# State space step: where ScalarE scales the output weights and makes the weights' high parts, ahead of or behind the second half's exponential

## The chip, the core and the metric

The kernel runs on one core of a Trainium2 chip. The metric is the device time of one execution in microseconds; the median of three runs is given. The engines are TensorE (PE; its weight loads are listed apart as PEld), VectorE (DVE), ScalarE (ACT), GpSimd (POOL) and SyncE (SP), which issues the transfers. Each engine works through its own queue in order, and they wait for one another by semaphores.

## The reference

Two decoder layers run over 8 sequences of 128 tokens with 512 features: attention, linear cross attention, LoRA feed-forward, then a Mamba2 state space layer, cross attention and a routed LoRA layer, each with a residual and a layer norm behind it. The change touches the state space layer alone. Cut to what matters:

```python
proj = hidden_states @ in_proj_w.T                 # 512 -> gate 8192, xBC 10240, dt 128
gate, xBC, dt = jnp.split(proj, [INTER, INTER + CONV_DIM], axis=-1)
xBC = silu(causal_depthwise_conv(xBC, conv_w, K=4) + conv_b)
x, Bm, Cm = jnp.split(xBC, [INTER, INTER + NG * SS], axis=-1)
dt = clip(softplus(dt + dt_bias), 0.001, 100.0)
cs = cumsum(dt * -arange(1, NH + 1))               # per head, over the 128 tokens
Lmat = where(tri, exp(cs[l] - cs[s]), 0)           # per head
Y = einsum((C @ B^T) * Lmat, x * dt) + x * D       # 128 heads of 64, 8 groups for B and C
yg = Y * silu(gate)
out = yg * rsqrt(mean(yg**2 over a group of 1024) + EPS) * norm_w
return out @ out_proj_w.T
```

All sequences are as long as one chunk of the scan, so no state is carried on.

## The kernel before, in words

The function `state_space` works on features in 64 chunks of 128 (two heads each); 8 chunks make a group, with its own B and C. The 1024 tokens (8 sequences) are two halves of 512 columns. Products with weights are split in three (`split_products`, L222): high by high, low by high, high by low, where the high part is the value rounded to a narrower type by ScalarE (`high`, L1169) and the low part the rest, which GpSimd makes by a subtraction (`low`, L1122, and L1138 for the output weights).

Each engine has its own `step(g, k, ch, n, i)` for chunk n (place ch in group g, buffer i = n mod 2). `run` calls it in a loop of pairs, the last two pairs written out, and a `tail` behind each group.

TensorE, per step: differences of the cumulated decays for the first half (L1545), transposes of `xs` of the first half into a y bank (L1537), the x product of chunk n+1 for the first half, then transposes, differences and x product of the second half, the two gate products of chunk n+1, and the state products of both halves (L1570). The first x product of a step waits for `wi_lo`, GpSimd's low part of chunk n+1's weights (`m_wil`).

VectorE, per half: clamp of the differences (`hold`, L1399), the scaled x (`m_xdt`, L1384), the mask (L1390: exponential times C·B, both in SBUF), three taps of the convolution of chunk n+1 (L1304). At the step's end it adds the skip term to the state product of each half (`m_yg`, L1409), which frees the y banks.

GpSimd: the low part of the output weights of chunk n (`m_wol`, behind ScalarE's `wo_hi`), the low part of the input weights of chunk n+2 (`m_wil`, behind `wi_hi`), then for each half y times gate (L1149), its square (L1152) and the running sum (L1155).

ScalarE: for each half the exponential (L1241) and the first tap of chunk n+1 (L1176); scaling of the output weights by the norm's weights (`m_raw_out`, L1247), their high part (`m_woh`), the high part of chunk n+2's input weights (`m_wih`); then the SiLUs of x (`m_xs`, L1182) and of the gate (L1260). Exponential and SiLU take a table load each, so there are two per step. SyncE loads chunk n+4's input weights when `m_wil` of chunk n+2 is made and chunk n+2's output weights when `m_wol` of chunk n is made; ahead of both it waits for the second clamp, to load the decays of chunk n+1.

Of the kernel before, what the change touches and what calls it, by code (L numbers as in the profile page):

```python
# [10 lines left out]
ACT = mybir.ActivationFunctionType  # L11
# [61 lines left out]
def at(i, n=1):  # L73

    return slice(i, i + n) if isinstance(i, int) else bass.ds(i, n)


def carry(eng):

    eng.nop(nofuse=True)  # L80
# [823 lines left out]
C_TAP, C_BIAS, C_D, C_NORM, C_N = 0, 4, 5, 6, 7  # L904


def state_space(nc, c, t, res, norm, parts, w_dt, dt_bias, w_chunks, w_out, w_bc, chunk_params, bc_params):
# [11 lines left out]
    with ExitStack() as s:  # L919
        def sb(name, shape, dtype=F32):  # L920
            return s.enter_context(nc.sbuf_tensor("m_" + name, shape, dtype))

        def sem(name):
            return c.enter_context(nc.semaphore("m_" + name))
# [4 lines left out]
        raw_in = [sb(f"raw_in{i}", [P, KT, 2 * P]) for i in range(2)]  # L929
        raw_out = [sb(f"raw_out{i}", [P, D]) for i in range(2)]  # L930
        raw_bc = sb("raw_bc", [P, KT, 2 * P])
        wih = [sb(f"wih{i}", [P, KT, 2 * P], F32R) for i in range(2)]
        wil = [sb(f"wil{i}", [P, KT, 2 * P], F32R) for i in range(2)]
        woh, wol = sb("woh", [P, CG, D], F32R), sb("wol", [P, CG, D], F32R)
# [45 lines left out]
        raw_in_sem = [sem("raw_in0"), sem("raw_in1")]  # L980
        raw_out_sem = [sem("raw_out0"), sem("raw_out1")]
        raw_bc_sem, bc_hi, bc_lo, bc_ready = (sem(n) for n in ("raw_bc", "bc_hi", "bc_lo", "bc_ready"))
        wi_hi, wi_lo, wo_hi, wo_lo = (sem(n) for n in ("wi_hi", "wi_lo", "wo_hi", "wo_lo"))
# [13 lines left out]
        def x_place(g, ch, half):  # L997

            return ring_x, g * 18 + ch * 2 + half + 6, g * 20 + ch * 2 + half + 6

        def gate_use(g, ch, half):
            return g * 18 + ch * 2 + half + 2
# [30 lines left out]
        def left(n, ahead):  # L1033

            return not isinstance(n, int) or n + ahead < CHUNKS

        def col(n, k):
            return par[:, bass.ds(n * C_N + k, 1)] if not isinstance(n, int) else par[:, n * C_N + k:n * C_N + k + 1]
# [5 lines left out]
        with nc.Block() as block:  # L1044
# [122 lines left out]
            def _(act):  # L1167
                def high(dst, src, done, scale=1.0):
                    nc.scalar.activation(dst, src, ACT.Copy, scale=scale).then_inc(done, 1)  # L1169

                def tap(place, half, w, bias):

                    ring, use, _ = place
                    bank = ring.to_read(act, use, half)
                    carry(act)
                    nc.scalar.activation(conv[:, half], bank[:, :], ACT.Identity, scale=w, bias=bias)\  # L1176
                        .then_inc(tapped, 1)

                def silu(place, dst, half, done):
                    ring, use, _ = place  # L1180
                    ring.wait_taken(act, use)
                    nc.scalar.activation(dst, conv[:, half], ACT.Silu).then_inc(done, 1)  # L1182
# [53 lines left out]
                project(0, 0, 4, 1)  # L1236

                def step(g, k, ch, n, i):
                    for half in range(2):
                        ring_d.wait_taken(act, n * 2 + half)  # L1240
                        nc.scalar.activation(decay[:, half], decay[:, half], ACT.Exp).then_inc(decayed, 1)  # L1241
                        if left(n, 1):
                            act.wait_ge(xs_ready, n * 2 + half + 1)
                            tap(x_place(g, ch, half), half, col(n + 1, C_TAP + 3), col(n + 1, C_BIAS))
                    act.wait_ge(raw_out_sem[i], (g * 4 + k) * 16 + 16)
                    carry(act)
                    nc.scalar.activation(raw_out[i][:, :], raw_out[i][:, :], ACT.Copy, scale=col(n, C_NORM)).then_inc(wo_hi, 1)  # L1247
                    act.wait_ge(wo_hi, n * 2 + 1)
                    carry(act)
                    high(woh[:, at(ch), :].rearrange("p a n -> p (a n)"), raw_out[i][:, :], wo_hi)  # L1250
                    if left(n, 2):
                        act.wait_ge(raw_in_sem[i], (g * 4 + k) * 16 + 32)
                        high(wih[i][:, :, :], raw_in[i][:, :, :], wi_hi)
                    if left(n, 1):
                        for half in range(2):
                            silu(x_place(g, ch, half), xs[:, 1 - i, half], half, xs_ready)
                        for half in range(2):
                            bank = ring_g.to_read(act, gate_use(g, ch, half), half)
                            act.wait_ge(summed, n * 2 + half + 1)
                            nc.scalar.activation(gate[:, 1 - i, half], bank[:, :], ACT.Silu).then_inc(ring_g.freed, 1)  # L1260

                def tail(g, more):
# [26 lines left out]
                    if more:  # L1289
                        act.wait_ge(bc_ready, g * 4 + 8)  # L1290
                        ring_y.to_read(act, y_use(g, 0, OUT + B - 1))

                run(act, step, tail, lambda g: split_bc(g + 1))

            @block.vector
# [987 lines left out]
```

## Time and profile before

| | us |
|---|---|
| median of 3 runs (lowest, highest) | 2388.34 (2387.05, 2392.07) |
| profiled execution, its time | 2388.33 |
| profiled execution, its span | 2386.6 |
| TensorE busy | 2231.8 (94%) |
| VectorE busy | 1570.7 (66%) |
| ScalarE busy | 1180.7 (49%) |
| GpSimd busy | 824.5 (35%) |
| mean granted clock of TensorE, share of full speed | 0.972 |

The span runs from the first to the last instruction of the program; the profiled execution's own time stands 1.7 us above it. Busy shares are averages over all stages; the state space stage lies at about 400 to 1900 us of the span. Starts and lengths in the rows are rounded to 0.01 us, consecutive equal instructions are merged into one row, and instructions of one engine may overlap by about 0.1 us.

### The profile page before, as it was taken

To read this page: it belongs to the slowest core of one execution; us is meant where nothing else is said; L and a number is where in the kernel's file an instruction comes from. 1 tells how busy PE (TensorE), PEld (TensorE's weight loads), DVE (VectorE), ACT (ScalarE), POOL (GpSimd) and SP (SyncE) were. 2 spreads that over 40 slices of the span, in tenths; PEclk is the share of its full clock that TensorE was granted. 3 is DMA by queue.
4 is the path that set the end of the run, shared out by engine and by line. 5 is a ranking of instruction groups with operands and counts; after the bars stand their busy time and mean duration, and the time that the engine had idled before them with its cause. 6 is when DMAs were issued, how large, how long until landed. Compare 5 with 4: busy or idle time off the path is not lost. (4 is left out here: it accounts for less than half of the span.)

```text
span 2386.6 us, 40167 instructions
## 1 busy us (share of the span) xinstructions
PE 2231.8 (94%) x12992; PEld 1788.4 (75%) x12992; DVE 1570.7 (66%) x2358; ACT 1180.7 (49%) x1703; POOL 824.5 (35%) x583
## 2 busy tenths in 40 slices
PE   7999877899999999999999999999997799999987
PEld 6777665677777777777777777877876678777766
DVE  5445667776676676676686587577585555656567
ACT  4444423664564464464465465465374255445441
POOL 0000022573473474374375275275175100000001
PEclk9999888999999999999999999999998899999988
DMA  3000101111011011011011011011010200010000
GB/s 124 9 18 0 33 26 67 47 54 36 28 54 36 27 54 36 27 54 36 21 47 49 14 54 49 14 54 41 14 46 6 92 1 10 0 40 0 1 1 36
DMA packets 39421, 80.96 MB, mean 34 GB/s; under 512 B 8712, under 2 KB 10376, under 8 KB 39368
## 3 DMA queue, kind: packets, MB, share of 16 engines
q1 hardware_dynamic: 39288, 80.01, 10.0%
q8 instruction: 31, 0.51, 0.1%
q0 software_dynamic: 80, 0.26, 0.0%
q14 instruction: 22, 0.18, 0.0%
HBM read 77.37 MB, written 2.88 MB: 34 GB/s over the span
## 5 line engine op out<-in xcount | busy, mean ns | idle before, releaser
L1304 DVE SCALAR_TENSOR_TENSOR m_conv<-m_x,m_par,m_conv 128x508 f32<-128x508 f32 (+2 forms) x384 | 284.1, 740 | 25.8 <-ACT m_conv L1176 3.9
L1390 DVE TENSOR_TENSOR m_decay<-m_decay,m_cb 128x1024 f32<-128x1024 f32 x128 | 197.9, 1546 | 122.1 <-ACT m_decay L1241 122.1
L1241 ACT ACTIVATE m_decay<-m_decay 128x1024 f32<-128x1024 f32 x128 | 135.8, 1061 | 280.0 <-DVE m_decay L1399 279.3
L222 PE MATMUL m_x<-m_x_high,m_wih 128*128 128x512 f32 x512 | 214.7, 419 | 21.4 <-POOL m_wil L1122 16.8
L1149 POOL TENSOR_TENSOR m_yg<-m_yg,m_gate 128x512 f32 (+1 forms) x128 | 220.6, 1723 | 1.5 <-DVE m_yg L1409 1.5
L1418 DVE TENSOR_TENSOR m_ygl<-m_yg,m_ygh 128x512 fp32r<-128x512 f32 x128 | 88.9, 695 | 180.2 <-ACT m_ygh L1169 179.4
L222 PE MATMUL m_y<-m_woh,m_ygh 128*128 128x512 f32 x512 | 202.5, 396 | 2.0 <-DVE m_ygl L1418 1.4
L222 PE MATMUL m_x<-m_x_high,m_wil 128*128 128x512 f32 x512 | 201.6, 394 | 0.0
L222 PE MATMUL m_x<-m_x_low,m_wih 128*128 128x512 f32 x512 | 200.4, 391 | 0.0
L222 PE MATMUL m_y<-m_wol,m_ygh 128*128 128x512 f32 x512 | 199.9, 390 | 0.0
L222 PE MATMUL m_y<-m_woh,m_ygl 128*128 128x512 f32 x512 | 199.9, 390 | 0.0
L222 PE MATMUL m_g<-m_x_high,m_wih 128*128 128x512 f32 x512 | 199.2, 389 | 0.0
L222 PE MATMUL m_g<-m_x_low,m_wih 128*128 128x512 f32 x512 | 199.2, 389 | 0.0
L1169 ACT ACTIVATE m_ygh<-m_yg 128x512 fp32r<-128x512 f32 x128 | 80.5, 629 | 239.9 <-PE m_y L222 232.6
L222 PE MATMUL m_g<-m_x_high,m_wil 128*128 128x512 f32 x512 | 199.1, 389 | 0.0
L1138 POOL TENSOR_TENSOR m_wol<-m_raw_out,m_woh 128x512 f32 (+1 forms) x64 | 82.4, 1287 | 308.0 <-ACT m_woh L1169 308.0
L1155 POOL TENSOR_TENSOR m_squares<-m_squares,m_gate 128x512 f32<-128x512 f32 x128 | 165.9, 1296 | 10.0
L1399 DVE TENSOR_SCALAR m_decay<-m_d 128x1024 f32<-128x1024 f32 x128 | 155.6, 1216 | 5.5 <-DVE m_cb L1316 5.5
L1122 POOL TENSOR_TENSOR m_wil<-m_raw_in,m_wih 128x1024 fp32r<-128x1024 f32 x64 | 152.0, 2377 | 0.0
L222 PEld LDWEIGHTS m_x<-m_x_high,m_wih 128*128 128x128 f32 x512 | 96.4, 188 | 65.3 <-issue 42.9
L1944 PE MATMUL c_bank<-c_km,c_qz 128*128 128x512 f32 x256 | 140.4, 632 | 2.8 <-DVE c_work L1842 2.5
L1152 POOL TENSOR_TENSOR m_gate<-m_yg 128x512 f32 (+1 forms) x128 | 133.4, 1042 | 18.9 <-POOL m_yg L1149 7.1
(369 smaller groups left out, 5242.9 us busy)
## 6 DMA issues: line engine op xcount, KB each, us to landing
m_raw_in<-in_w_chunks SPq DMA_DIRECT2D x64, 512.0 KB, 3.4
m_raw_out<-in_w_out SPq DMA_DIRECT2D x64, 256.0 KB, 3.5
a_raw<-in_w_attn SPq DMA_DIRECT2D x4, 1024.0 KB, 9.5
m_raw_bc<-in_w_bc SPq DMA_DIRECT2D x8, 512.0 KB, 4.4
a_xin<-in_x SPq DMA_DIRECT2D x4, 512.0 KB, 3.5
res<-in_x SPq DMA_DIRECT2D x1, 2048.0 KB, 17.7
l_cin<-in_ctx SPq DMA_DIRECT2D x8, 256.0 KB, 2.7
m_diff_s<-cs_parts SPq DMA_DIRECT2D x128, 6.0 KB
```

What stands on the lines that cost most here:

```text
L222: ins = nc.tensor.matmul(out, a, b, start=first and k == 0 and m == 0, stop=last and k == n - 1 and m == 2)
L1122: nc.gpsimd.tensor_tensor(dst, src, high_part.bitcast(F32), ALU.subtract).then_inc(done, 1)
L1138: nc.gpsimd.tensor_tensor(wol[:, at(ch), :].rearrange("p a n -> p (a n)"), raw_out[i][:, :], woh[:, at(ch), :].rearrange("p a n -> p (a n) ...
L1149: nc.gpsimd.tensor_tensor(y, y, gate[:, i, half], ALU.mult).then_inc(gated, 1)
L1152: nc.gpsimd.tensor_tensor(gate[:, i, half], y, y, ALU.mult).then_inc(squared, 1)
L1155: nc.gpsimd.tensor_tensor(sums, sums, gate[:, i, half], ALU.add).then_inc(summed, 1)
L1241: nc.scalar.activation(decay[:, half], decay[:, half], ACT.Exp).then_inc(decayed, 1)
L1304: ins = nc.vector.scalar_tensor_tensor(out=acc[:, :, d:], in0=bank[:, :, :P - d], scalar=taps(TAPS - 1 - d), in1=acc[:, :, d:], op0=ALU.mu ...
L1390: nc.vector.tensor_tensor(decay[:, half], decay[:, half], cb[:, 4 * half:4 * half + 4, :].rearrange("p b l -> p (b l)").unsqueeze(1) .to_b ...
L1399: nc.vector.tensor_scalar(decay[:, half].rearrange("p h n -> p (h n)"), bank[:, :], 0.0, None, ALU.min).then_inc(ring_d.freed, 1)
L1418: nc.vector.tensor_tensor(ygl[m][:, :, :], yg[:, 4 * m:4 * m + 4, b * P:(b + 1) * P], ygh[m][:, :, :].bitcast(F32), ALU.subtract).then_inc ...
L1944: nc.tensor.matmul(bank[:, :].rearrange("p (h k) -> p h k", h=M1), qz[:, r, e, j * P:(j + 1) * P], km[:, :, e, j * P:(j + 1) * P], start=T ...
```

## The change

In ScalarE's step, the block that waits for the output weights, scales them, makes their high part and the high part of the input weights becomes a function `weights` and is called behind the first half's exponential and tap. Before, it stood behind the second half's. Nothing else differs.

```diff
                 def step(g, k, ch, n, i):
+                    def weights():
+                        act.wait_ge(raw_out_sem[i], (g * 4 + k) * 16 + 16)
+                        carry(act)
+                        nc.scalar.activation(raw_out[i][:, :], raw_out[i][:, :], ACT.Copy, scale=col(n, C_NORM)).then_inc(wo_hi, 1)
+                        act.wait_ge(wo_hi, n * 2 + 1)
+                        carry(act)
+                        high(woh[:, at(ch), :].rearrange("p a n -> p (a n)"), raw_out[i][:, :], wo_hi)
+                        if left(n, 2):
+                            act.wait_ge(raw_in_sem[i], (g * 4 + k) * 16 + 32)
+                            high(wih[i][:, :, :], raw_in[i][:, :, :], wi_hi)
+
                     for half in range(2):
                         ring_d.wait_taken(act, n * 2 + half)
                         nc.scalar.activation(decay[:, half], decay[:, half], ACT.Exp).then_inc(decayed, 1)
                         if left(n, 1):
                             act.wait_ge(xs_ready, n * 2 + half + 1)
                             tap(x_place(g, ch, half), half, col(n + 1, C_TAP + 3), col(n + 1, C_BIAS))
-                    act.wait_ge(raw_out_sem[i], (g * 4 + k) * 16 + 16)
-                    carry(act)
-                    nc.scalar.activation(raw_out[i][:, :], raw_out[i][:, :], ACT.Copy, scale=col(n, C_NORM)).then_inc(wo_hi, 1)
-                    act.wait_ge(wo_hi, n * 2 + 1)
-                    carry(act)
-                    high(woh[:, at(ch), :].rearrange("p a n -> p (a n)"), raw_out[i][:, :], wo_hi)
-                    if left(n, 2):
-                        act.wait_ge(raw_in_sem[i], (g * 4 + k) * 16 + 32)
-                        high(wih[i][:, :, :], raw_in[i][:, :, :], wi_hi)
+                        if half == 0:
+                            weights()
                     if left(n, 1):
                         for half in range(2):
                             silu(x_place(g, ch, half), xs[:, 1 - i, half], half, xs_ready)
```

## Rows read from the trace of the kernel before

**Rows 1.** Window of one group: length, busy us (instructions) per engine, clock, DMA share, GB/s.

```profile
core 0: us, PE busy (x) PEld busy (x) DVE busy (x) ACT busy (x) POOL busy (x), PEclk, DMA share, GB/s
784.00:957.00 173.00, 169.72 (x969) 134.40 (x968) 123.33 (x160) 97.95 (x127) 96.54 (x67) 1.00 0.12 41
```

**Rows 2.** Waits of TensorE, 440 to 1825 us: total us, times, longest.

```profile
PE m_x L222 <- POOL m_wil L1122: 16.8, 53, 0.4
```

**Rows 3.** Timeline of all engines around one such wait: start us, us, what.

```profile
902.01 1.15 ACT L1182 ACTIVATE m_xs<-m_conv 128x512 f32<-128x512 f32 x2
...
902.34 0.39 PE L1545 MATMUL m_d<-m_diff_l,m_diff_s 27*128 27x512 bf16 x2
...
902.84 0.65 PE L1537 MATMUL m_y<-ident,m_xs 128*128 128x128 f32 x4
...
903.77 0.36 SPq L1051 DMA_DIRECT2D m_raw_in<-in_w_chunks  x1
...
903.79 0.49 PE L222 MATMUL m_x<-m_x_high,m_wih 128*128 128x512 f32 x1 [0.30 <-POOL m_wil L1122]
```

**Rows 4.** Timeline of ScalarE over the step before that wait.

```profile
888.65 1.28 ACT L1241 ACT_TABLE_LOAD   x1
889.95 1.06 ACT L1241 ACTIVATE m_decay<-m_decay 128x1024 f32<-128x1024 f32 x1
891.67 0.78 ACT L1176 ACTIVATE m_conv<-m_x,m_par 128x512 f32<-128x512 f32 x1 [0.66 <-PE m_x L222]
896.60 1.06 ACT L1241 ACTIVATE m_decay<-m_decay 128x1024 f32<-128x1024 f32 x1 [4.15 <-DVE m_decay L1399]
...
898.23 0.71 ACT L1247 ACTIVATE m_raw_out<-m_raw_out,m_par 128x512 f32<-128x512 f32 x1
899.11 0.63 ACT L1169 ACTIVATE m_woh<-m_raw_out 128x512 f32 x1 [0.18 <-ACT m_raw_out L1247]
899.65 1.04 ACT L1169 ACTIVATE m_wih<-m_raw_in 128x1024 fp32r<-128x1024 f32 x1
900.71 1.28 ACT L1182 ACT_TABLE_LOAD   x1
```

**Rows 5.** Timelines of VectorE over the same step and into the next.

```profile
887.70 1.22 DVE L1399 TENSOR_SCALAR m_decay<-m_d 128x1024 f32<-128x1024 f32 x1
...
891.04 1.97 DVE L1390 TENSOR_TENSOR m_decay<-m_decay,m_cb 128x1024 f32<-128x1024 f32 x1 [1.53 <-ACT m_decay L1241]
...
895.35 1.21 DVE L1399 TENSOR_SCALAR m_decay<-m_d 128x1024 f32<-128x1024 f32 x1
...
897.69 1.23 DVE L1390 TENSOR_TENSOR m_decay<-m_decay,m_cb 128x1024 f32<-128x1024 f32 x1 [0.53 <-ACT m_decay L1241]
...
901.82 0.75 DVE L1409 SCALAR_TENSOR_TENSOR m_yg<-m_xs,m_par,m_y 128x512 f32 x1 [0.69 <-PE m_y L1570]
...
903.23 1.22 DVE L1399 TENSOR_SCALAR m_decay<-m_d 128x1024 f32<-128x1024 f32 x1
```

**Rows 6.** Timeline of GpSimd over the same step.

```profile
888.10 1.28 POOL L1149 TENSOR_TENSOR m_yg<-m_yg,m_gate 128x512 f32 x1
...
890.65 1.28 POOL L1155 TENSOR_TENSOR m_squares<-m_squares,m_gate 128x512 f32<-128x512 f32 x1
891.89 2.28 POOL L1149 TENSOR_TENSOR m_yg<-m_yg,m_gate 128x512 f32 x1
...
895.43 1.30 POOL L1155 TENSOR_TENSOR m_squares<-m_squares,m_gate 128x512 f32<-128x512 f32 x1
900.00 1.29 POOL L1138 TENSOR_TENSOR m_wol<-m_raw_out,m_woh 128x512 f32 x1 [3.27 <-ACT m_woh L1169]
901.24 2.36 POOL L1122 TENSOR_TENSOR m_wil<-m_raw_in,m_wih 128x1024 fp32r<-128x1024 f32 x1
```

**Rows 7.** DMA issues of the page: KB each, median us from issue to landing.

```profile
m_raw_in<-in_w_chunks SPq DMA_DIRECT2D x64, 512.0 KB, 3.4
```

**Rows 8.** Timeline of VectorE over the last steps.

```profile
1798.74 1.22 DVE L1399 TENSOR_SCALAR m_decay<-m_d 128x1024 f32<-128x1024 f32 x1
...
1813.83 1.22 DVE L1399 TENSOR_SCALAR m_decay<-m_d 128x1024 f32<-128x1024 f32 x1
```

## The prediction

> **What bounds the kernel now.** I began with the page's busy shares (TensorE 94%, VectorE 66%, ScalarE 49%, GpSimd 35%, in the table above) and then cut the state space stage into windows of one group each. In such a window TensorE is busy 169.72 of 173 us at a granted clock of 1.00, which is the 2.4 GHz level [rows 1]. So the stage is TensorE's, and only its 3.3 us of holes per group can be won. The view of TensorE's waits names most of them: 53 times the first x product of a step waited for `m_wil`, 16.8 us in all, 0.32 us each [rows 2]. The chain of waits that ended last covers only the last two per cent of the span, so the steps had to be read from timelines.
>
> The all-engine timeline around one such wait [rows 3] shows two holes. The differences end at 902.34 + 0.39 = 902.73 and the transposes of `xs` start at 902.84: 0.11 us. They end at 903.49 and the x product starts at 903.79: 0.30 us, released by GpSimd's low part, which ended at 901.24 + 2.36 = 903.60 [rows 6]. The first hole belongs to ScalarE: the first of its two `xs` SiLUs ends near 902.01 + 0.62 = 902.63, 0.2 us ahead of the transposes. The other thing that they need, the first half's read of the y bank by VectorE, was done at 901.82 + 0.75 = 902.57 [rows 5].
>
> Why is GpSimd late? It idled 3.27 us ahead of `m_wol`, until ScalarE's `m_woh` was there [rows 6]; ScalarE makes that only behind the second half's tap, though it had idled 4.15 us ahead of the second exponential [rows 4]. And the SiLU is late because the weights (898.23 to 900.69) push the table load in front of it to 900.71 [rows 4].
>
> **The change part by part.** No instruction is added or removed. Three ScalarE instructions per step move up: scaling 0.71, `m_woh` 0.63, `m_wih` 1.04, with their link 898.23 to 900.69 = 2.46 us [rows 4]. None issues a DMA.
>
> *Their new place.* The first tap ends at 891.67 + 0.78 = 892.45, so they fill 892.45 to 894.9. The second exponential can't start before VectorE's second clamp, 895.35 + 1.21 = 896.56 [rows 4, 5]. That idle time hides them at no cost, with 1.6 us to spare. Behind the new waits for the loads stand the second exponential, its mask and the state product; a load lands in 3.4 us [rows 7], and SyncE issued one for two steps ahead at 903.77 [rows 3], some 20 us before its use even now. SyncE's queue waits for the second clamp first and then for `m_wil`; both come no later. Cost: nothing; if that cover went, each us beyond the spare one would go onto VectorE's chain.
>
> *GpSimd.* `m_wol` and `m_wil` (1.29 and 2.36 us) no longer wait for ScalarE. They start when GpSimd is through with its squares, at 895.43 + 1.30 = 896.73 instead of 900.00 [rows 6]. Even with a delay of 1 us `m_wil` is ready some 2 us before the x product. The 0.32 us wait goes: 16.8 us. Lower bound of this term: 0, if something else ends that hole; I see nothing, since the second x product of a step, which waits for no new weight, has no such hole. Upper bound 55 x 0.32 = 17.6 (63 steps project, and the eight that open a group have no such wait).
>
> *The first hole.* The table load follows the second tap directly, at 898.2 instead of 900.71, so the first SiLU is done over 2 us earlier and the transposes wait at most for the y bank. That was read 0.16 us before TensorE was free (902.57 against 902.73). Per group: 3.28 us of holes, less 7 x 0.32 = 2.24, leaves 1.04 [rows 1, 2]; I keep 0.2 for the tail's own waits, so 0.8, and in six groups of full weight 5 us (bounds 0, if the y bank takes the wait over, and 7 x 0.8 = 5.6).
>
> The sum: 16.8 + 5 = 21.8 us. A second way to it: in the last steps `m_wil` comes early, for there is no chunk left behind them. From 1798.74 to 1813.83 a step took 15.09 us [rows 8], where an ordinary one takes 15.5 (15.53 from the clamp at 887.70 to that at 903.23 [rows 5], which is the longer of two lengths that alternate). 0.40 us by 54 steps is 21.6.
>
> *VectorE and GpSimd at one port.* This is where the change could cost. The first mask took 1.97 us, the second 1.23 [rows 5]. The first asked at 891.04, while GpSimd's squares ran (until 891.93), and ended at 893.01: 1.23 us of work that began 0.15 us before those squares' recorded end. GpSimd's next product, dispatched at 891.89, took 2.28 us and ended 1.16 us behind the mask, against 1.28 undisturbed [rows 6]. So a mask and a GpSimd instruction run one after the other, and who asks first goes first. The Trainium skill (GPSIMD Engine Reference, Key points) says that GpSimd shares its SBUF interfaces with VectorE and that VectorE instructions with two SBUF inputs contend; the trace agrees, 1.97 against 1.23 us. By that rule, which speaks against the change, the weights' low parts that used to run beside PSUM work now meet the second mask; what they cost there decides the rival below.
>
> I work out the meeting in the times of this step. GpSimd's first product no longer waits for `m_wil`; it starts 0.26 us (what `m_wol` took behind `m_woh`: 899.74 to 900.00) behind the bank's read, 902.83 instead of 903.60, so the chain of squares moves up 0.75 us and the first squares end at 891.2. The first exponential follows the clamp (888.95 instead of 889.95), the first mask asks at about 890.0, gets the port when those squares let go and ends at 892.3, 0.75 earlier. The tap (TensorE earlier by 0.43) ends at 892.0 and doesn't hold the taps up. So all of VectorE moves up 0.75 us, and the second mask asks 897.69 - 891.93 = 5.76 us behind the first squares' end. GpSimd: second squares 895.43 - 891.93 = 3.50 behind it, `m_wol` 1.24 later at 4.74, `m_wil` another 1.24 later at 5.98 [rows 6]. The mask asks during `m_wol`, 0.22 us ahead of `m_wil`, and waits 0.1 to 0.2 us: about nothing, since VectorE gains 0.32 of slack on top of the 0.69 us that it idled for the state product [rows 5].
>
> Span 2386.6 and time 2388.33 of the profiled execution agree with the median 2388.34, so 21.8 comes off either: **2366.5 us**.
>
> **Rivals.**
> 1. *The second mask loses the port to `m_wil`.* If VectorE comes 0.25 us later than worked out, `m_wil` holds the port until 5.98 + 2.36 - 0.15 = 8.2, the mask ends at 9.4 instead of 7.1, and the next `m_yg`, 4.13 - 0.69 - 1.23 = 2.2 us behind it, comes at 11.6 on that scale, where the step without holes wants 901.39 - 891.2 = 10.2. TensorE's transposes then wait 1.4 us; the step takes 15.1 + 1.4 = 16.5 against 15.5: 1.0 us by 54 is 54, **2442 us**. In every second step it gives 2388.3 + 27 x (1.0 - 0.4) = **2404**. Against it: the order on paper, and that it would then have to persist. For it: the margin is a tenth of the chain that it is worked out from.
> 2. *Only `m_wil`'s hole goes*, because the y bank takes the first hole over, or new holes of some hundredths stay: 2388.3 - 16.8 = **2371.5**; with half of that hole left, 2380.
> 3. *Nothing changes*: a wait takes the removed one's place in the same spot (the second exponential late behind the moved work, by over 1.6 us). **2388**. Against it: 4.15 us of idle time for 2.46 of work.
>
> **How the numbers follow.** Forecast, both holes (2362 to 2370): 0.60. Rival 2 (2370 to 2383): 0.17. Rival 3: 0.07. Rival 1, whole or in part (2393 to 2445): 0.16. The range 2361 to 2389 takes in the first three and leaves rival 1 out. Measurement tells 0.2%, 4.8 us, from no change; so faster 0.77, same 0.07, slower 0.16.
>
> **What the profile after would show.** Right: TensorE's wait for `m_wil` gone from its waits, busy above 172 of 173 us; ScalarE idle some 1.5 us ahead of the second exponential; no wait of GpSimd for `m_woh`; clamp to clamp 15.1 us; the second mask below 1.6 us. Rival 1: the second mask at 2.5 to 3.6 us and the transposes waiting for `m_yg`. Rival 2: the transposes wait for `m_yg` by hundredths. What would make the prediction wrong above all is the order of two requests 0.22 us apart.

## The result and the profile after

The changed kernel takes 2350.09 us (median of 4 runs, 2349.70 to 2350.85) against 2388.47 before on the same chip (4 runs, 2387.05 to 2392.07). The ratio is 0.9837 [0.982, 0.9854]: 38.4 us faster, 1.8 times the forecast 21.8 and outside its range. The profiled execution has a span of 2349.1 us, where before it was 2386.6.

Both holes are gone. Here is TensorE's timeline at the head of a step (start us, us, what), to be held against [rows 3]:

```profile
886.80 0.39 PE L1549 MATMUL m_d<-m_diff_l,m_diff_s 27*128 27x512 bf16 x2
887.12 0.66 PE L1541 MATMUL m_y<-ident,m_xs 128*128 128x128 f32 x4
887.53 0.48 PE L222 MATMUL m_x<-m_x_high,m_wih 128*128 128x512 f32 x1
```

The starts say more than the ends. From the differences to the transposes it is 0.32 us now and was 902.84 - 902.34 = 0.50; from the transposes to the x product it is 0.41 and was 903.79 - 902.84 = 0.95 [rows 3]. The transposes' row is as long as before, 0.66 us, yet the x product starts 0.41 us after the row's start, inside it. So the row before a wait ends later than the moment at which the next one could have started (the profile's ends of matmuls are modelled). In medians of all steps, measured start to start, those two pieces went from 0.51 to 0.32 and from 0.96 to 0.41 us, the other six pieces stayed within 0.02, and the step went from 15.48 to 14.71 us: 0.77 us, where I had forecast 0.40.

The waits of TensorE between 440 and 1775 us (total us, times, longest) no longer have the line of [rows 2]; the longest totals left are small:

```profile
PE m_y L222 <- DVE m_ygl L1422: 1.4, 7, 0.2
PE m_d L1549 <- DVE m_decay L1403: 0.4, 1, 0.4
PE m_y L1541 <- DVE m_yg L1413: 0.2, 1, 0.2
```

A window of 180 us in the middle of the stage, in the columns of [rows 1], has 0.28 us without TensorE, where 173 us before had 3.28, at the same granted clock of 1.00 (2.4 GHz):

```profile
780.00:960.00 180.00, 179.72 (x1027) 144.31 (x1025) 131.80 (x166) 101.37 (x132) 103.77 (x67) 1.00 0.12 39
```

The page's line of busy times shows the same trap from the other side. TensorE's instructions are the same 12992, but its busy time was 2231.8 us and is 2218.3. Within the stage (427.67 to 1813.05 us before, 427.50 to 1772.30 after) it fell by 17.2 us, from 1357.95 to 1340.79, at a granted clock of 1.00 in both: that was never work. The time without a TensorE row fell by 23.4 us there, from 27.4 to 4.0, near the forecast 21.8. So the forecast found the recorded idle time, and missed what stood under "busy".

```profile
PE 2218.3 (94%) x12992; PEld 1790.4 (76%) x12992; DVE 1598.8 (68%) x2358; ACT 1188.0 (51%) x1703; POOL 880.4 (37%) x583
```

ScalarE's timeline of the step before, against [rows 4]: the three moved instructions stand in what was idle time, 1.96 us of it is left ahead of the second exponential, and the table load follows at 883.00.

```profile
874.23 1.06 ACT L1252 ACTIVATE m_decay<-m_decay 128x1024 f32<-128x1024 f32 x1
876.13 0.78 ACT L1176 ACTIVATE m_conv<-m_x,m_par 128x512 f32<-128x512 f32 x1 [0.84 <-PE m_x L222]
876.81 0.71 ACT L1242 ACTIVATE m_raw_out<-m_raw_out,m_par 128x512 f32<-128x512 f32 x1
877.70 0.63 ACT L1169 ACTIVATE m_woh<-m_raw_out 128x512 f32 x1 [0.18 <-ACT m_raw_out L1242]
878.24 1.05 ACT L1169 ACTIVATE m_wih<-m_raw_in 128x1024 fp32r<-128x1024 f32 x1
881.25 1.06 ACT L1252 ACTIVATE m_decay<-m_decay 128x1024 f32<-128x1024 f32 x1 [1.96 <-DVE m_decay L1403]
883.00 1.28 ACT L1182 ACT_TABLE_LOAD   x1
```

VectorE's and GpSimd's timelines of the same step, against [rows 5, 6]. The first mask asks while GpSimd's squares (875.30) hold the port and takes 2.33 us. The second asks at 882.34, during `m_wol`, 0.24 us ahead of `m_wil` at 882.58, and takes 1.36; `m_wil` is stretched to 3.38.

```profile
875.33 2.33 DVE L1394 TENSOR_TENSOR m_decay<-m_decay,m_cb 128x1024 f32<-128x1024 f32 x1 [0.53 <-ACT m_decay L1252]
...
882.34 1.36 DVE L1394 TENSOR_TENSOR m_decay<-m_decay,m_cb 128x1024 f32<-128x1024 f32 x1 [0.53 <-ACT m_decay L1252]
...
886.28 1.49 DVE L1413 SCALAR_TENSOR_TENSOR m_yg<-m_xs,m_par,m_y 128x512 f32 x2 [0.36 <-PE m_y L1574]
```

```profile
875.30 1.28 POOL L1155 TENSOR_TENSOR m_squares<-m_squares,m_gate 128x512 f32<-128x512 f32 x1
876.53 2.28 POOL L1149 TENSOR_TENSOR m_yg<-m_yg,m_gate 128x512 f32 x1
880.08 1.29 POOL L1155 TENSOR_TENSOR m_squares<-m_squares,m_gate 128x512 f32<-128x512 f32 x1
881.32 1.30 POOL L1138 TENSOR_TENSOR m_wol<-m_raw_out,m_woh 128x512 f32 x1
882.58 3.38 POOL L1122 TENSOR_TENSOR m_wil<-m_raw_in,m_wih 128x1024 fp32r<-128x1024 f32 x1
```

Where the 38.4 us come from: from the differences of the first step to those of the last, the stage took 1385.4 us and takes 1344.8, 40.6 us less; it ends 40.8 us earlier. About 3 us come back behind it, in the attention stage that follows. These are two neighbouring rounds of it, after:

```profile
1966.00:2068.00 102.00, 99.12 (x616) 79.11 (x616) 57.85 (x89) 51.36 (x90) 2.58 (x2) 0.97 0.02 5
2068.00:2169.00 101.00, 98.05 (x619) 78.04 (x620) 58.32 (x89) 51.37 (x90) 2.59 (x2) 0.98 0.08 24
```

and the same two before:

```profile
2007.00:2107.00 100.00, 97.33 (x615) 77.31 (x613) 57.35 (x88) 51.38 (x90) 2.58 (x2) 0.98 0.02 5
2107.00:2206.00 99.00, 96.18 (x616) 76.17 (x616) 57.90 (x89) 51.36 (x90) 2.58 (x2) 1.00 0.08 24
```

The work is the same and the granted clock a little lower, by 0.01 and 0.02: 203 us against 199. Why it was granted lower there wasn't tried. It doesn't come with the new order: in experiment 5 below, which keeps that order and its steps, what lies behind the stage takes 573.9 us at a mean granted clock of 0.93, before it was 573.6 at 0.93, and here it is 576.8 at 0.92.

### The profile page after: what moved, and what is told of

Its sections match the earlier page's. It is cut to its first block and busy times, and to the rows that moved or that the text cites. A ratio compares the mean times of both kernels' runs of the same rounds, so it can differ in the third digit from the quotient of the medians.

```text
span 2349.1 us, 40167 instructions
## 1 busy us (share of the span) xinstructions
PE 2218.3 (94%) x12992; PEld 1790.4 (76%) x12992; DVE 1598.8 (68%) x2358; ACT 1188.0 (51%) x1703; POOL 880.4 (37%) x583
## 5 line engine op out<-in xcount | busy, mean ns | idle before, releaser
L1394 DVE TENSOR_TENSOR m_decay<-m_decay,m_cb 128x1024 f32<-128x1024 f32 x128 | 226.0, 1766 | 69.1 <-ACT m_decay L1252 69.1
L1122 POOL TENSOR_TENSOR m_wil<-m_raw_in,m_wih 128x1024 fp32r<-128x1024 f32 x64 | 206.4, 3226 | 0.0
L1122 POOL TENSOR_TENSOR m_ygl<-m_raw_bc,m_ygh 128x512 fp32r<-128x512 f32 x16 | 20.2, 1284 | 317.1 <-ACT m_ygh L1169 317.1
L791 POOL TENSOR_TENSOR res<-f_xs,f_bias 128x512 f32 (+1 forms) x8 | 12.6, 1577 | 335.7 <-DVE f_xs L210 335.7
```

Of the source, the lines that this page charges most:

```text
L1122: nc.gpsimd.tensor_tensor(dst, src, high_part.bitcast(F32), ALU.subtract).then_inc(done, 1)
L1394: nc.vector.tensor_tensor(decay[:, half], decay[:, half], cb[:, 4 * half:4 * half + 4, :].rearrange("p b l -> p (b l)").unsqueeze(1) .to_b ...
```

## The experiments

Two questions stood open. Why did the step gain twice what its holes were read at? And was the port, which the forecast feared, met with luck or with room? Where copies were added, ScalarE writes a tile that nobody reads, and the rest of the computation is as in the kernel that they were added to. Each ratio is against the kernel before on the same chip: 2389.43 us for experiments 1 to 4, 2387.88 for 5 and 6, 2388.61 for 7.

**1. Only `m_wih` early.** The scaling and `m_woh` stay behind the second tap.

```diff
-def weights():
+def weights_out():
     ... wait for raw_out, scaling, m_woh
+def weights_in():
     ... wait for raw_in, m_wih
     if half == 0:
-        weights()
+        weights_in()
+weights_out()          # behind the loop over the halves
```

> Only the high part of the input weights (1.04 us) moves behind the first tap; scaling and high part of the output weights stay behind the second. Theory A, a loop: before the change a step was set by a loop through three engines (GpSimd's low parts, its products and squares, VectorE's first mask behind them at the shared port, taps, second clamp, ScalarE's second exponential and tap, scaling, high part of the output weights, GpSimd's low parts again). This move doesn't shorten it, since the output weights' low part stands in front of the input weights' in GpSimd's queue: steps stay at 15.5 us, 2388 us (2385 to 2390), and TensorE's wait for m_wil only grows by what its first hole loses. Theory B, separate holes as in the prediction: the table load comes 0.95 us earlier, the first hole (0.51 against 0.32 us from the differences' start to the transposes' start) goes: 0.19 us by 47 steps, 9 us, 2379 us.

Measured: 2371.19 us, ratio 0.9925 [0.9911, 0.9938]. Both theories missed: the kernel gains nearly half of the whole. The step is 15.17 us. TensorE (same columns) shows the first hole closed, 0.31 us start to start, and the second still there, 0.87:

```profile
884.12 0.39 PE L1552 MATMUL m_d<-m_diff_l,m_diff_s 27*128 27x512 bf16 x2
884.43 0.66 PE L1544 MATMUL m_y<-ident,m_xs 128*128 128x128 f32 x4
885.30 0.49 PE L222 MATMUL m_x<-m_x_high,m_wih 128*128 128x512 f32 x1 [0.21 <-POOL m_wil L1122]
```

Here 0.21 us are recorded as a wait, but 0.87 - 0.41 = 0.46 are lost. GpSimd still waits 3.10 us for `m_woh`, so how could the step get shorter than 15.48 at all? VectorE answers, in the step before:

```profile
872.17 1.27 DVE L1397 TENSOR_TENSOR m_decay<-m_decay,m_cb 128x1024 f32<-128x1024 f32 x1 [0.53 <-ACT m_decay L1254]
...
874.39 2.51 DVE L1311 SCALAR_TENSOR_TENSOR m_conv<-m_x,m_par,m_conv 128x508 f32<-128x508 f32 x3 [0.95 <-ACT m_conv L1176]
```

and GpSimd:

```profile
872.44 2.14 POOL L1155 TENSOR_TENSOR m_squares<-m_squares,m_gate 128x512 f32<-128x512 f32 x1
...
881.49 1.29 POOL L1138 TENSOR_TENSOR m_wol<-m_raw_out,m_woh 128x512 f32 x1 [3.10 <-ACT m_woh L1169]
```

The table load and the exponential behind it come earlier, so the first mask asks at 872.17, 0.27 us ahead of the squares, and takes 1.27 us in place of 1.97 [rows 5]. The mask no longer waits for GpSimd, and VectorE then waits 0.95 us for the tap instead. That suggested that before, the step was a loop: `m_wil` late, so the next gated product and squares late, so (through the port) the first mask late, so the taps, the second clamp, the second exponential, the second tap, scaling, `m_woh`, `m_wol` and `m_wil` late again. Experiment 4 tests that.

**2. Only the scaling and `m_woh` early.** The reverse of experiment 1.

```diff
     if half == 0:
-        weights()
+        weights_out()
+weights_in()           # behind the loop over the halves
```

> Only scaling and high part of the output weights (1.4 us) move behind the first tap; the high part of the input weights stays behind the second. Theory A (loop): m_wol runs early, m_wil needs only the one high part that now comes 1.4 us sooner, so m_wil ends some 1.7 us earlier and the loop shrinks to 13.8 us, under TensorE's own 14.7: the whole gain, 2350 to 2353 us. Theory B' (both high parts have to be early, since m_wil is what TensorE waits for and its source is still late): a part of the gain, 2365 to 2375 us.

Measured: 2348.73 us, ratio 0.9833 [0.9818, 0.9848], as the first theory says (1.3 us under its range). The step is 14.71 us, the whole gain, and the two intervals overlap. `m_wih` early is worth nothing beside it. In this order `m_wil` waits for `m_wih` behind the second mask and meets nothing, in GpSimd's timeline:

```profile
868.64 2.38 POOL L1122 TENSOR_TENSOR m_wil<-m_raw_in,m_wih 128x1024 fp32r<-128x1024 f32 x1 [1.38 <-ACT m_wih L1169]
```

**3. The first hole alone.** Five copies behind the second tap of the changed kernel hold the table load back by 2.33 us.

```diff
 if half == 0:
     weights()
+pad(512, 512, 512, 512, 64)   # behind the loop: copies, 128 x so many, into a spare tile
```

> The changed kernel, with five copies by ScalarE that nobody reads (2.4 us) where the weights used to stand, behind the second tap, so that the table load and the SiLUs of x come as late as before while the weights stay early. It measures what the first hole was worth by itself. Theory A: the first SiLU is ready 1.1 us behind the y bank's read, the transposes wait for it, and a step takes 14.9 us instead of 14.71: 11 us more, 2361 us. Rival: the SiLU's lateness was only a symptom of the same loop and costs nothing without it: 2350 us. Rival: it costs its recorded hole alone, 0.12 us: 2357 us.

Measured: 2353.64 us, ratio 0.9847 [0.9833, 0.986], 3.5 us more than the changed kernel. The intervals of the two overlap, so the steps in the trace decide. The time lies between the figures expected: the hole is neither gone nor back in every step. Steps alternate, 14.94 and 14.72 us; 21 of them have the hole in full, some 0.22 us each, two at the stage's start lose 0.64 and 0.79, and the stage is 6.3 us longer than in the changed kernel. Two steps in a row on TensorE, one with 0.54 us between the starts and one with 0.35:

```profile
877.88 0.39 PE L1557 MATMUL m_d<-m_diff_l,m_diff_s 27*128 27x512 bf16 x2
878.42 0.65 PE L1549 MATMUL m_y<-ident,m_xs 128*128 128x128 f32 x4
...
892.81 0.39 PE L1557 MATMUL m_d<-m_diff_l,m_diff_s 27*128 27x512 bf16 x2
893.16 0.65 PE L1549 MATMUL m_y<-ident,m_xs 128*128 128x128 f32 x4
```

A late SiLU is a hole of its own, but it doesn't feed itself: a step that loses 0.22 us leaves the next one on time. It is the smaller part of the gain.

**4. The loop through the port cut elsewhere.** The kernel before, with ScalarE's order untouched; VectorE alone puts the first mask behind the second clamp, away from GpSimd's squares.

```diff
 hold(half)
-weights(half)          # dt * x, then mask
+if half == 1:
+    mask_decay(0)
+weights(half)          # dt * x alone
+if half == 1:
+    mask_decay(1)
 convolve
```

> The kernel before, with one edit on VectorE: the first half's mask stands behind the second clamp instead of ahead of the first half's taps, so that the taps no longer stand behind the mask's wait at the shared port. ScalarE's order is that of before. Theory A (the loop passes through the port): the taps start when the first tap's start value is there, 6.15 us behind m_yg instead of 6.61, and the loop with it: steps of 15.0 to 15.1 us, 2362 to 2368 us. Rival (the lateness of m_wil comes from TensorE's own x product by way of the tap, not through the port): nothing moves, 2388 us.

Measured: 2371.87 us, ratio 0.9926 [0.9911, 0.9941]. The rival of no change is out and the loop is shown: 17.6 us come without moving one ScalarE instruction. The time is 4 us above the first theory's range. The first mask now takes 1.22 us, and VectorE waits for the tap instead, as in experiment 1. VectorE's timeline:

```profile
874.59 2.51 DVE L1304 SCALAR_TENSOR_TENSOR m_conv<-m_x,m_par,m_conv 128x508 f32<-128x508 f32 x3 [2.74 <-ACT m_conv L1176]
...
878.15 1.22 DVE L1392 TENSOR_TENSOR m_decay<-m_decay,m_cb 128x1024 f32<-128x1024 f32 x1
```

The step is 15.18 us, as in experiment 1 (15.17). So there is a second loop under the first: x product, first tap, taps on VectorE, second clamp, second exponential and tap, scaling, `m_woh`, `m_wol`, `m_wil`, and the next x product. In experiment 4 its links are recorded as waits: the first tap for the x product 0.62 us, the taps for the tap 2.74, the second exponential for the clamp 3.86, `m_wol` for `m_woh` 3.96. In both experiments the x product still waits for `m_wil`, by 0.21 and 0.23 us of recorded idle time. Only with `m_woh` ahead of the second exponential are both loops cut, and TensorE's own 14.71 us are left.

**5 and 6. Is the port met with room?** Copies behind the moved work push the second exponential back: four of 128x512, then a fifth of 128x256.

```diff
 if half == 0:
     weights()
+    pad(512, 512, 512, 512)        # 5
+    pad(512, 512, 512, 512, 256)   # 6
```

> The changed kernel, with four copies of 128x512 by ScalarE that nobody reads (2.2 us) between the weights and the second exponential, where ScalarE idled 1.9 us. The second exponential starts about 0.1 us later (9.7 instead of 9.65 us behind m_yg), so the second mask asks at 10.8, still ahead of m_wil, which is dispatched at 10.98. Theory P (who asks first at the port goes first): nothing changes, 2350 us (2349 to 2352). Rival (ScalarE's spare time is the bound): the 0.1 us is paid, 6 us, 2356.

> As the run before, with a fifth copy of 128x256 (0.3 us more): the second exponential starts at about 10.0, the second mask asks at 11.1 us, 0.1 us behind m_wil's dispatch at 10.98. Theory P: m_wil holds the port until 13.2, the mask ends 2.3 us later than now, VectorE has 0.36 us of slack, so a step takes 1.9 us more: 2350 + 54 x 1.9 = 2455 us. Rival (the port is shared by turns within an instruction, or the mask's lateness is only its own): the mask is 0.35 us late, within VectorE's slack: 2350 to 2355 us.

Measured: 2350.60 us, ratio 0.9834 [0.981, 0.9857], and 2439.54 us, ratio 1.0209 [1.0185, 1.0234]. Nothing is lost with four copies, and 89 us with five. With four, the second mask on VectorE and `m_wil` on GpSimd:

```profile
871.71 1.37 DVE L1402 TENSOR_TENSOR m_decay<-m_decay,m_cb 128x1024 f32<-128x1024 f32 x1 [0.53 <-ACT m_decay L1259]
```

```profile
871.96 3.38 POOL L1123 TENSOR_TENSOR m_wil<-m_raw_in,m_wih 128x1024 fp32r<-128x1024 f32 x1
```

The mask asks 0.25 us first and `m_wil` is stretched, as without copies: VectorE's wait for the exponential is 0.53 us in both, so the four copies only filled ScalarE's idle time of 1.96 us. With five that wait is 0.80 us. The order is left by 0.27 us of lateness: VectorE, then GpSimd, then TensorE:

```profile
900.29 3.47 DVE L1402 TENSOR_TENSOR m_decay<-m_decay,m_cb 128x1024 f32<-128x1024 f32 x1 [0.80 <-ACT m_decay L1259]
```

```profile
900.29 2.40 POOL L1123 TENSOR_TENSOR m_wil<-m_raw_in,m_wih 128x1024 fp32r<-128x1024 f32 x1
```

```profile
906.69 0.66 PE L1549 MATMUL m_y<-ident,m_xs 128*128 128x128 f32 x4 [1.40 <-DVE m_yg L1421]
```

They ask within 0.01 us of each other (the trace has `m_wil` at 900.285 and the mask at 900.295), `m_wil` goes first, the mask takes 3.47 us, and the transposes wait 1.40 us for `m_yg`, as in the prediction's first rival. A step behind such a mask takes 16.6 us, 1.9 more than 14.71, and the stage 1438.0 us where experiment 5 has 1344.7: 93 more. My figure of 2455 counted 54 such steps. But in the step that opens a group the two don't meet, for `m_wil` starts 2.8 us ahead of the mask there, and the step behind it loses only 0.39 us. A small part of the 93 us is the granted clock, 0.99 over the stage where the other runs have 1.00: the groups in which it fell took 189.8 us, the others 188.8, so about 4 us by that estimate.

**7. Lateness without the meeting.** Experiment 2's order with 17 copies of 128x128, 3.4 us, ahead of the second exponential. If being late costs, this costs as well; if only the order at the port does, it is free, since `m_wil` then waits for `m_wih` anyhow.

```diff
 if half == 0:
     weights_out()
+    pad(17)               # 17 copies of 128x128
+weights_in()              # behind the loop, as in experiment 2
```

> The kernel in which only scaling and high part of the output weights stand early, with 17 small copies by ScalarE that nobody reads (3.4 us) ahead of the second exponential, so that the second mask asks at about 11.05 us behind m_yg, as late as in the run with five larger copies that lost the port and took 2440 us. Here m_wil isn't dispatched until ScalarE has made the input weights' high part, behind the second tap, at about 12.7. Theory P (who asks first at the port goes first, and nothing else was dear in that run): the mask runs alone in 1.2 us, VectorE's slack takes the 0.3 us, 2349 us (2347 to 2354). Rival (the late exponential itself was dear): about 2440 us.

Measured: 2350.08 us, ratio 0.9833 [0.9816, 0.9849]. On VectorE and on GpSimd:

```profile
872.31 1.22 DVE L1404 TENSOR_TENSOR m_decay<-m_decay,m_cb 128x1024 f32<-128x1024 f32 x1 [0.90 <-ACT m_decay L1260]
```

```profile
873.97 2.38 POOL L1123 TENSOR_TENSOR m_wil<-m_raw_in,m_wih 128x1024 fp32r<-128x1024 f32 x1 [1.74 <-ACT m_wih L1170]
```

The second mask asks 11.14 us behind the step's `m_yg`, later than in experiment 6 (11.03), and loses nothing. So the 89 us there come from the port's order, but for the few of the granted clock, which fell within the stage in that run alone. Experiment 2's order is as fast as the changed kernel and keeps its time under a delay at which the changed kernel has lost it. No version was faster than both by more than their intervals.

## Why the prediction was wrong in size

**The places were right.** Both holes that it named are gone, for the causes that it gave: `m_wil` no longer waits for `m_woh` at the end of the step, and the SiLU's table load no longer stands behind the weights. ScalarE's idle time hid the move (1.96 us left where 1.5 were forecast); the y bank took over nothing; SyncE and the loads showed nothing new.

**The failed step is the price of the two holes**: "They end at 903.49 and the x product starts at 903.79: 0.30 us", and 0.11 us per step for the other, which was put at 5 us in all; 16.8 + 5 = 21.8 us. I priced a hole as the idle time between a recorded end and the next start, and took the waits' sum for the same reason. But the recorded end of the row before a wait isn't the time at which the next instruction could have begun. Where nothing waits, the x product starts 0.41 us behind the transposes' start, inside their 0.66 us. So the second hole was 0.96 - 0.41 = 0.55 us, not 0.32, and the first 0.51 - 0.32 = 0.19, not 0.11. By the medians that is 0.74 of the 0.77 us that a step gained. The right price stood in the trace of before: the step that opens a group waits for no new weight, and there TensorE's timeline reads

```profile
612.61 0.39 PE L1545 MATMUL m_d<-m_diff_l,m_diff_s 27*128 27x512 bf16 x2
612.93 0.66 PE L1537 MATMUL m_y<-ident,m_xs 128*128 128x128 f32 x4
613.34 0.47 PE L222 MATMUL m_x<-m_x_high,m_wih 128*128 128x512 f32 x1
```

0.32 and 0.41 us, in a step of 14.72. With it, 54 x (15.5 - 14.72) = 42 us would have been the forecast for the stage, and 41 were measured.

**The second way to the sum repeated the error.** It took a late step of 15.09 us [rows 8] for one without holes. That step has 0.75 us from the transposes to the x product, so a wait was still in it. `m_wil` for the last chunk is made in the step ahead; it ends at 1798.98 us and the x product starts at 1799.03, so it didn't come early there. Two ways that agreed at 21.6 and 21.8 were no check, because neither had looked at a step that waits for nothing. "Busy 169.72 of 173" [rows 1] hid the rest in the same manner: I took 3.3 us per group as all that could be won, and the group's period fell by 5.18, from 182.29 to 177.11.

**The holes were treated as two stalls side by side; the larger one was a loop.** The prediction saw that VectorE moves up when `m_wil` does, but not that this closes a circle: 15.48 us through the port, 15.17 through the tap, 14.71 on TensorE alone (experiments 1, 4 and 2). It didn't change the forecast here, since the change cuts both, but for one half of the change it did: one expectation had nothing for `m_wih` alone and the other 9 us, and it gained 18.

**The meeting at the port came as worked out**: the second mask asks 0.24 us ahead of `m_wil`, forecast 0.22, and waits 0.14. The first mask was forecast to end at the squares' release and does. GpSimd's first product came 0.42 us behind the bank's read and not 0.26, held by the gate's SiLU (1.49 us of wait for `m_gate`); the margin stood, as mask and `m_wil` both follow the squares behind that product. One order was closer and not counted as a risk: the first mask asks 0.03 us behind those squares (875.33 against 875.30), and no run tries the changed kernel with these two the other way round. The first rival, met in experiment 6, had the right mechanism, and its step of 16.5 us and its 2442 us lie near the 16.6 and 2439.54 measured. That is luck in part: it took 15.1 us for a step without holes, 1.4 us for the loss and 54 steps for it, and the runs show 14.71, 1.9 and fewer steps. VectorE's idle time ahead of `m_yg` is 0.36 us and not the 1.0 that 0.69 + 0.32 would make, probably for the most part because the step became 0.77 us shorter and not 0.40.

**What stays open:** why the granted clock outside this stage differs from one profiled execution to the next. Over the nine kernels the stage starts at 426.7 to 431.7 us, though nothing ahead of it was changed, and what lies behind it takes 570.8 to 576.8 us. That covers the 3 us given back. It also covers experiments 1 and 4, whose stage gained 15 and 16 us and whose time 18: there the profiled execution was the slowest of its runs, 14 us below that of before.

## What to carry to other kernels

Price a wait of TensorE from start to start, against the same pair of instructions in an iteration that waits for nothing; the recorded idle time gave little more than half of it here, and "busy" held the rest. When a stall has been named, follow its releaser back until the chain meets itself: a step that is longer than its busiest engine's work is a loop over engines, and one move can cut it while the next loop waits right behind. Where two engines share a port, ask who dispatches first and by how much, and prefer the order in which the long instruction is held back by a dependence.

## What the runs showed of the hardware that was not expected

That a mask and a GpSimd instruction run one after the other, in the order in which they ask, was forecast from the rows of before. Not expected was how sharp the edge is: 0.25 us ahead of `m_wil` the mask took 1.37 us (0.15 us ahead, in one step of experiment 6, 1.26), and 0.01 us behind it 3.47. By that the kernel went from 2350.60 to 2439.54 us. The Trainium skill (GPSIMD Engine Reference, Key points) says that VectorE instructions with two SBUF inputs contend with GpSimd for its SBUF interfaces; the traces agree, with 1.22 us for the mask beside no GpSimd work and 3.47 with `m_wil` ahead of it.

In these traces TensorE's rows in front of a wait hold time that isn't work: the same four transposes are recorded as 0.65 or 0.66 us whether the next product starts 0.95 us after their start or 0.41.
